# Expert stage in blocks of 256 rows: up products of 256 columns, four load buffers, up part one block ahead

### What does this kernel compute?

```python
    logits = jnp.einsum('btd,ed->bte', x, router_w)
    expert_ids = jnp.argmax(jax.nn.softmax(logits, axis=-1), axis=-1)
    mask = jax.nn.one_hot(expert_ids, E, dtype=x.dtype)      # E = 8
    h = jnp.einsum('btd,edh->ebth', x, expert_fc)            # 128 -> 512
    h = jnp.square(jax.nn.relu(h))
    out_e = jnp.einsum('ebth,edh->ebtd', h, expert_proj)     # 512 -> 128
    output = jnp.einsum('ebtd,bte->btd', out_e, mask)
    ...
    x = x + gb * ffn(h)
```

### What was edited?

The number of rows in a block becomes 256 and the number of blocks 40. A load brings 256 rows as two halves of 128 into one of four buffers, not 128 rows into one of eight. The up products stream 256 columns with each piece of weights; the down products are done for each half. Relu, square, splits, sums and gates act on both halves in one instruction, and two scatters send them. The transposes run two blocks ahead, not three, and the up products one ahead, not two. On VectorE the finish of a block comes after the splitting of the next block's activations, where it came before it. The core of the diff:

```diff
 WORD = 4
-UP_AHEAD = 2
+UP_AHEAD = 1
+LD = 4
...
     NTOK = NB * N
-    CAP = NTOK + P
-    NBLK = NT + E - 1 + (-(NT + E - 1)) % BR
+    RB = 2 * P
+    CAP = NTOK + RB
+    NBLK = NTOK // RB + E - 1 + (-(NTOK // RB + E - 1)) % BR
     W = 3 * D + 4
...
     NOBODY = float(4 * NTOK)
-    rows_dram = nc.dram_tensor("routed_rows", (E * CAP + P, W), F32, kind="Internal").ap()
+    rows_dram = nc.dram_tensor("routed_rows", (E * CAP + RB, W), F32, kind="Internal").ap()
     mod_dram = nc.dram_tensor("mod_rows", (NB, 6 * D), F32, kind="Internal").ap()
...
         past_j = free[:, E * NBLK:2 * E * NBLK].rearrange("p (e j) -> p e j", e=E)
-        relu = free[:, 4 * HID:6 * HID].rearrange("p (k h) -> p k h", k=2)
-        act2 = free[:, 6 * HID:8 * HID].rearrange("p (k h) -> p k h", k=2)
+        relu = free[:, 0:4 * HID].rearrange("p (k h) -> p k h", k=2)
+        act2 = free[:, 4 * HID:8 * HID].rearrange("p (k h) -> p k h", k=2)
         row_f = sb("row_f", [P, NBLK])
...
         free = probs[:].rearrange("p r n -> p (r n)")
-        b_in = free[:, 0:BR * W].rearrange("p (k w) -> p k w", k=BR)
-        act2_lo = rest[:].rearrange("p r n -> p (r n)")[:, 0:2 * HID].rearrange("p (k h) -> p k h", k=2)
-        hT = sb("hT", [P, 2, P])
-        hT_lo = sb("hT_lo", [P, 2, P], BF16)
-        y_s = sq[:, 0:2 * D].rearrange("p (k d) -> p k d", k=2)
-        y_g = sq[:, 2 * D:4 * D].rearrange("p (k d) -> p k d", k=2)
-        y_fin = qkv[:].rearrange("p a n -> p (a n)")[:, 0:4 * D].rearrange("p (k d) -> p k d", k=4)
-        tok_i = sb("tok_i", [P, 4, 1], U32)
+        b_in = free[:, 0:LD * 2 * W].rearrange("p (k h w) -> p k h w", k=LD, h=2)
+        act2_lo = rest[:].rearrange("p r n -> p (r n)")[:, 0:4 * HID].rearrange("p (k h) -> p k h", k=2)
+        hT = sb("hT", [P, 2, RB])
+        hT_lo = sb("hT_lo", [P, 2, RB], BF16)
+        y_s = sq[:, 0:4 * D].rearrange("p (k h d) -> p k h d", k=2, h=2)
+        y_g = sb("y_g", [P, 2, 2, D])
+        y_fin = qkv[:].rearrange("p a n -> p (a n)")[:, 0:8 * D].rearrange("p (k h d) -> p k h d", k=LD, h=2)
+        tok_i = sb("tok_i", [P, LD, 2], U32)
...
             def load(j, k):
-                wait(sp, f_yf, j + 1 - BR)
+                wait(sp, f_yf, j + 1 - LD)
                 base = sp.value_load(row_tab[0:1, bass.ds(j, 1)] if not isinstance(j, int) else row_tab[0:1, j:j + 1],
                                      min_val=0, max_val=E * CAP)
-                sp.dma_start(b_in[:, k, :], rows_dram[bass.ds(base, P), :]).then_inc(f_ld[k], 16)
+                sp.dma_start(b_in[:, k % LD, :, :],
+                             rows_dram[bass.ds(base, RB), :].rearrange("(h p) w -> p h w", p=P)).then_inc(f_ld[k % LD], 16)
...
             ends = nc.values_load_multi_w_load_instructions(
-                fill_i[0:1, :], engines=[mybir.EngineType.SP], min_val=0, max_val=E * CAP - P)[1]
+                fill_i[0:1, :], engines=[mybir.EngineType.SP], min_val=0, max_val=E * CAP - RB)[1]
             for e in range(E):
-                sp.dma_start(rows_dram[bass.ds(ends[e], P), :], filler[:]).then_inc(f_fill, 16)
+                sp.dma_start(rows_dram[bass.ds(ends[e], RB), :].rearrange("(h p) w -> p h w", p=P),
+                             filler[:].rearrange("p (o w) -> p o w", o=1).broadcast_to([P, 2, W])).then_inc(f_fill, 16)
             sp.wait_ge(f_map, MAP_STEPS)
...
                 wait(act, f_hL, j - 1)
-                a.copy(hT[:, k % 2, :], ps_o[:, k % 2, 0:P]).then_inc(f_hT, 1)
+                a.copy(hT[:, k % 2, :], ps_o[:, k % 2, 0:RB]).then_inc(f_hT, 1)
...
                 wait(act, f_sq, j - 1)
-                a.activation(relu[:, k % 2, :], ps_s[:, 0, k % 2, :], ACT.Relu).then_inc(f_rl, 1)
+                a.activation(relu[:, k % 2, :], ps_s[:, k % 2, :, :].rearrange("p a n -> p (a n)"), ACT.Relu).then_inc(f_rl, 1)
...
-            run_blocks(act, (copy_hT, 3), (do_relu, UP_AHEAD), (square, UP_AHEAD))
+            run_blocks(act, (copy_hT, 2), (do_relu, UP_AHEAD), (square, UP_AHEAD))
...
-                wait(dve, f_sc[k % 4], 4 * (j - k % 4))
-                wait(dve, f_ld[k], 16 // BR * (j - k) + 16)
-                v.tensor_copy(tok_i[:, k % 4, :], b_in[:, k, TOK:TOK + 1])
+                q = k % LD
+                wait(dve, f_sc[q], 32 // LD * (j - q))
+                wait(dve, f_ld[q], 16 // LD * (j - q) + 16)
+                v.tensor_copy(tok_i[:, q, :], b_in[:, q, :, TOK])
                 wait(dve, f_D, j + 1)
...
-                v.tensor_reduce(y_s[:, k % 2, :], bank[:, 0:2 * D].rearrange("p (two d) -> p d two", two=2),
+                v.tensor_reduce(y_s[:, k % 2, :, :], bank[:].rearrange("p (h two d) -> p h d two", h=2, two=2),
                                 AX_X, ALU.add).then_inc(f_ys, 1)
                 wait(dve, f_ys, j + 1)
-                v.tensor_tensor(y_g[:, k % 2, :], y_s[:, k % 2, :], b_in[:, k, 2 * D:3 * D], ALU.mult).then_inc(f_yg, 1)
+                v.tensor_tensor(y_g[:, k % 2, :, :], y_s[:, k % 2, :, :], b_in[:, q, :, 2 * D:3 * D], ALU.mult
+                                ).then_inc(f_yg, 1)
                 wait(dve, f_yg, j + 1)
-                v.tensor_tensor(y_fin[:, k % 4, :], y_g[:, k % 2, :], b_in[:, k, D:2 * D], ALU.add).then_inc(f_yf, 1)
-
-            run_blocks(dve, (split_hT, 3), (finish, 0), (split_act, UP_AHEAD))
+                v.tensor_tensor(y_fin[:, q, :, :], y_g[:, k % 2, :, :], b_in[:, q, :, D:2 * D], ALU.add
+                                ).then_inc(f_yf, 1)
+
+            run_blocks(dve, (split_hT, 2), (split_act, UP_AHEAD), (finish, 0))
...
-                wait(pe, f_ld[k], 16 // BR * (j - k) + 16)
+                q = k % LD
+                wait(pe, f_ld[q], 16 // LD * (j - q) + 16)
                 wait(pe, f_hT, j - 1)
-                te.transpose(ps_o[:, k % 2, 0:P], b_in[:, k, 0:D], ident[:]).then_inc(f_T, 1)
+                for h in range(2):
+                    last = te.transpose(ps_o[:, k % 2, h * P:(h + 1) * P], b_in[:, q, h, 0:D], ident[:])
+                last.then_inc(f_T, 1)
...
                         wc = w[:, bass.ds(e + c4 * P, P)]
-                        te.matmul(ps_s[:, 0, k % 2, c4 * P:(c4 + 1) * P], wc, top(hT[:, k % 2, :]),
-                                  start=(n == 0), stop=False)
-                        last = te.matmul(ps_s[:, 0, k % 2, c4 * P:(c4 + 1) * P], wc, hT_lo[:, k % 2, :],
-                                         start=False, stop=(n == 1))
+                        o = ps_s[:, k % 2, c4 // 2, (c4 % 2) * RB:(c4 % 2 + 1) * RB]
+                        te.matmul(o, wc, top(hT[:, k % 2, :]), start=(n == 0), stop=False)
+                        last = te.matmul(o, wc, hT_lo[:, k % 2, :], start=False, stop=(n == 1))
                 last.then_inc(f_F, 1)
...
                 for c4 in range(HC):
-                    cols = slice(c4 * P, (c4 + 1) * P)
                     w = pj_flat[:, bass.ds(2 * e + c4 * 2 * D, 2 * D)]
-                    for n, g2 in enumerate((top(act2[:, k % 2, :])[:, cols], act2_lo[:, k % 2, cols])):
-                        last = te.matmul(bank[:, 0:2 * D], g2, w, start=(c4 == 0 and n == 0),
-                                         stop=(c4 == HC - 1 and n == 1))
+                    for h in range(2):
+                        cols = slice(c4 * RB + h * P, c4 * RB + (h + 1) * P)
+                        for n, g2 in enumerate((top(act2[:, k % 2, :])[:, cols], act2_lo[:, k % 2, cols])):
+                            last = te.matmul(bank[:, h * 2 * D:(h + 1) * 2 * D], g2, w,
+                                             start=(c4 == 0 and h == 0 and n == 0),
+                                             stop=(c4 == HC - 1 and n == 1), skip_group_check=True)
                 last.then_inc(f_D, 1)
-            run_blocks(pe, (turn_rows, 3), (up, UP_AHEAD), (down, 0), group=load_experts)
+            run_blocks(pe, (turn_rows, 2), (up, UP_AHEAD), (down, 0), group=load_experts)
 # ---- launch: one core; inputs and outputs as the reference has them ----
```

More of the change, by code:

```diff
@@ L261, in build @@
         f_fill = sem("blocks_filled")
-        f_ld = [sem(f"block_loaded_{k}") for k in range(BR)]
+        f_ld = [sem(f"block_loaded_{k}") for k in range(LD)]
         f_T = sem("block_transposed")
@@ L273, in build @@
         f_yf = sem("y_finished")
-        f_sc = [sem(f"out_scattered_{k}") for k in range(4)]
+        f_sc = [sem(f"out_scattered_{k}") for k in range(LD)]
         def wait(eng, s, v):
@@ L442, in _ @@
                     load(BR * i + k, k)
-            for k in range(4):
-                sp.wait_ge(f_sc[k], 4 * NBLK)
+            for k in range(LD):
+                sp.wait_ge(f_sc[k], 32 * NBLK // LD)
         @block.gpsimd
@@ L545, in _ @@
             for k in range(PR):
-                pool.dma_start(rows_dram[E * CAP + k * P // PR:E * CAP + (k + 1) * P // PR, :],
-                               filler[k * P // PR:(k + 1) * P // PR, :]).then_inc(s_sc[k], 16)
```

(15 more changed lines are left out.)

### What did one profiled run look like?

How to read it: one execution, slowest core, us unless ns; L and a number is a source line. 1 busy time by engine, 2 the same in 40 slices (tenths; PEclk the granted TensorE clock), 3 DMA queues, 4 the chain that set the end, 5 groups by cost and what they waited for, 6 DMA issues and landing times. The chain is left out here.

```text
span 1488.5 us, 41245 instructions
## 1 busy us (share of the span) xinstructions
PE 1320.8 (89%) x13443; PEld 972.6 (65%) x13444; DVE 1252.6 (84%) x2806; ACT 917.2 (62%) x1575; POOL 798.9 (54%) x652
## 2 busy tenths in 40 slices
PE   3588999999999999999999999999999997389886
PEld 1256677676766666767676667666767775377775
DVE  4689899989898979898989798989898886477776
ACT  2366666666666666766666667666666663155554
POOL 3444465656565646565656465656564655143333
PEclk6599999999999999999999999999999998599998
DMA  2322221212121212121212111212120101333331
GB/s 55 60 61 54 54 58 35 56 30 52 35 60 30 53 29 54 31 53 35 56 30 57 29 51 34 52 35 56 30 58 18 34 19 37 122 107 98 98 102 53
DMA packets 138375, 77.19 MB, mean 52 GB/s; under 512 B 93721, under 2 KB 131758, under 8 KB 138176
## 3 DMA queue, kind: packets, MB, share of 16 engines
q1 hardware_dynamic: 131520, 57.58, 17.0%
q0 software_dynamic: 6656, 17.12, 3.2%
HBM read 34.96 MB, written 19.25 MB: 36 GB/s over the span
## 5 line engine op out<-in xcount | busy, mean ns | idle before, releaser
L610 ACT ACTIVATE probs<-ps_s 128x1024 f32<-128x1024 f32 x512 | 524.5, 1025 | 340.3 <-PE ps_s L1042 331.0
L842 DVE TENSOR_TENSOR rest<-probs 128x1024 bf16<-128x1024 f32 x512 | 639.8, 1252 | 13.9 <-issue 6.8
L1042 PE MATMUL ps_s<-q_T,k_T 128*128 128x512 f16 x2048 | 529.6, 381 | 4.5 <-DMA q_T<-qs 3.3
L1157 PE MATMUL ps_o<-v_hl,probs 128*128 128x129 bf16 x4096 | 521.4, 220 | 12.9 <-DVE rest L842 7.1
L1160 PE MATMUL ps_o<-v_hl,rest 128*128 128x129 bf16 x4096 | 521.0, 220 | 0.2 <-issue 0.2
L1157 PEld LDWEIGHTS ps_o<-v_hl,probs 128*128 128x128 bf16 x4096 | 399.1, 98 | 93.6 <-DVE rest L842 30.0
L1160 PEld LDWEIGHTS ps_o<-v_hl,rest 128*128 128x128 bf16 x4096 | 401.4, 98 | 52.2 <-issue 0.8
L479 POOL TENSOR_TENSOR o_sum<-o_raw 128x256 f32<-128x256 f32 x128 | 132.9, 1038 | 321.1 <-ACT o_raw L636 320.5
L1042 PEld LDWEIGHTS ps_s<-q_T,k_T 128*128 128x128 f16 x2048 | 192.1, 100 | 131.1 <-issue 4.6
L474 POOL TENSOR_TENSOR rq<-zz,power 128x10 f32<-128x10 f32 x64 | 179.0, 2797 | 56.3 <-DVE zz L745 56.3
L459 POOL DMA_INDIRECT out_dram<-qkv,tok_i x72 | 70.7, 982 | 127.4 <-DVE qkv L1006 123.3
(11 more groups left out here) (162 smaller groups left out, 1879.9 us busy)
## 6 DMA issues: line engine op xcount, KB each, us to landing
probs<-routed_rows SPq DMA_DIRECT2D x72, 194.0 KB, 2.4
x_in<-in_L_attn_x_dram SPq DMA_DIRECT2D x66, 64.0 KB, 1.9
x_res<-in_L_attn_x_dram SPq DMA_DIRECT2D x64, 64.0 KB, 1.8
pay<-mod_rows SPq DMA_DIRECT2D x64, 64.0 KB, 3.0
pj_in<-n_L_ffn_expert_proj_dram SPq DMA_DIRECT2D x8, 256.0 KB, 4.0
fc_sb<-in_L_ffn_expert_fc_dram SPq DMA_DIRECT2D x8, 256.0 KB, 4.0
routed_rows<-filler SPq DMA_DIRECT2D x8, 194.0 KB, 3.3
rows_f<-mod_rows SPq DMA_DIRECT2D x8, 192.0 KB, 3.2
```

Source lines behind the costliest of these rows:

```text
L610: a.activation(probs[:, k % RING, :], ps_s[:, k % 2, :, :].rearrange("p k n -> p (k n)"), ACT.Exp).then_inc(s_exp, 1)
L842: v.tensor_tensor(rest[:, s % RING, :], pr, top(pr), ALU.subtract).then_inc(s_rest, 1)
L1042: last = te.matmul(ps_s[:, s2 % 2, jc, :], k_T[:, kp, part, ch * P:(ch + 1) * P], q_T[:, kp, half, h, :], start=(part == 0), stop=(part == 1))
L1157: te.matmul(o, top(probs[:, s1 % RING, :])[:, cols_], vv, start=(jj == 0 and jc == 0 and it % 2 == 0), stop=False, skip_group_check=True)
```

### What were the times without the change?

| | us |
|---|---|
| time, median of 3 runs (lowest to highest) | 1487.92 (1487.08 to 1490.17) |
| the profiled execution: its time / its span | 1490.59 / 1488.5 |
| first transposes of the expert stage, from the span's start | 1291.8 |
| PE busy | 1320.8 (89%) |
| DVE busy | 1252.6 (84%) |
| ACT busy | 917.2 (62%) |

### What was predicted before the run?

The prediction expected the ring of load buffers to bind: 40 turns x 5.75 = 230 us, less 6 for early loads, plus 4 for filling and draining, 228 against 180, 48 us slower. It predicted 1535 us, range 1508 to 1562.

### Faster or slower?

Change in run time: +4.5%.

The changed kernel takes 1555.78 us (median of 4 runs, 1550.53 to 1561.34) against 1488.36 before: a ratio of 1.0453, 95% interval 1.0403 to 1.0502. It is 67 us slower. Its four runs lie in two pairs, 1550.5 and 1551.2 us at a mean granted clock of 0.97, 1560.4 and 1561.3 us at 0.94, and the profile is of the slowest.

What follows compares the result with a forecast made beforehand.

Steps and rivals of the forecast that it cites:

- the ring of four load buffers: Expert stage: each load waits until the block four turns back is finished; expected to bind, 228 us against 180.
- The reload closes a loop over two turns, 11.5 us long: Expert stage: from up product through finish, load, transposes and next up product takes 11.5 us, 5.75 a turn.
- The standstill: Expert stage: TensorE stands still for some 1.4 us of each turn.
- The place of the finish on VectorE counts: VectorE, expert stage: a block's finish, behind the next block's split, ends 5.2 us after the up product.
- A load of 388 KB lands in 3.1 us: Expert stage loads, issued by SyncE: 388 KB estimated to land in 3.1 us, against 2.4 for 194 KB.
- Standstills lower the clock, but only at the upper end of the range: TensorE, expert stage: standstills may lower the granted clock, 0.91 in some stretches already; counted only as the upper end, 1562 us.
- 4 us for a longer filling and draining of the pipeline: Start and end of the expert stage: longer filling and draining of the pipeline adds 4 us.
- TensorE alone would need 4.2 to 4.5 us a turn, so that without the loop the time would be about 1480 us: Expert stage, if loads arrive in time: TensorE's 4.2 us a turn and four pauses fewer give about 1480 us; faster 0.07.

### Why was the prediction right, and 21 us short?

The main cause of the 67 us is the ring of four load buffers: a load could not be issued until the block four turns back was finished, and it landed after TensorE wanted it. From 1310 to 1540 us TensorE stood still for 57.5 us, waiting for loads. With eight buffers of 256 rows and nothing else altered, the kernel took 1474.05 us, 82 us less than the changed kernel and 16 less than the kernel before. So the change is a loss of 82 us from the ring and a gain of 16 us from the rest, which lies in the blocks of 256 rows: with the old look-ahead and the old order on VectorE put back as well, the kernel took 1471.14 us, 19 less than the kernel before.

- *The reload closes a loop over two turns, 11.5 us long.* Right, at the full clock. The forecast added up relu, square, split, finish, issue, load, transposes and up product; where TensorE ran at its full clock the trace showed 11.4 to 11.7 us. Link by link: relu to split 3.3 us (3.35 forecast), finish 1.7 (1.65), from finish to issue 0.8 (0.87), the load 3.3 (3.1), transposes and up product 2.3 (2.3). That the sum fits so well is partly luck: the terms up to the end of the finish add up to 5.0 us, and 5.2 went into it, which made up for a load put 0.2 too short; and the 2.3 was taken as half of a TensorE turn of 4.5 us, which measured 3.75. The standstill was put at 1.4 us of each turn; from 1310 us on the trace shows 2.6 to 4.0 us in every second turn and at most 0.4 in the others.
- *The place of the finish on VectorE counts.* Right. With the finish put back before the split and nothing else altered, the loop was about 10 us and the kernel took 1514.5 us, 41 less. By an estimate, 18 loops that are each shorter by 1.54 us (11.5 less 9.96) make 28 of these; the clock, which showed 1.00 from 1320 to 1500 us, is what is left for most of the rest, and no run separates the two.
- *A load of 388 KB lands in 3.1 us.* It took 3.3; 194 KB took 2.4 before. The Trainium skill, page "DMA: Bandwidth & Descriptors", section "Anatomy of one DMA — SWDGE (gpsimd) path", fits a transfer issued from GpSimd by about 2.0 us and a term of the bytes; an estimate by it is 2.5 us for the small load and 2.9 for the large. These loads are issued from SyncE; the trace agrees on the small one and is 0.4 us above on the large.
- *Standstills lower the clock, but only at the upper end of the range.* This is the first step that was too small. They lowered it all through the stage: 0.74 to 0.91 of the full clock in every stretch of 20 us from 1300 to 1540 us (0.91 to 1.00 in the kernel before, from 1300 to 1460 us), with 1.2 GHz after standstills of about 3 us. Most loops held products at half rate: after the long standstill, transposes and up product took 3.1 to 4.2 us in 15 loops of 18, not 2.3. The loops, without the first and the last, took 12.6 us on average in the profiled execution, not 11.5. With twelve unused products added to each turn, ahead of the wait for the load, the clock showed 1.00 in nine of those twelve stretches, the loop was 11.6 us from 1340 us on, and the kernel took 1546.14 us, about 10 less. The Trainium skill, page "TensorE: Matmul & The Clock Gate", section "HAM oscillation — how this bites in real kernels", describes this pattern, a wait for a transfer in each pass of a loop that lets the clock fall before the next pass; the trace agrees, with 0.74 in the slowest stretch.
- *4 us for a longer filling and draining of the pipeline.* This is the second step that was too small; it was 12.8. The first relu came 8.5 us later, with filler rows that landed in 5.5 us where it was 3.3, and first transposes at 1297.4 us, not 1291.8; the drain was 4.3 us longer.
- *TensorE alone would need 4.2 to 4.5 us a turn, so that without the loop the time would be about 1480 us.* With eight buffers, and so without the loop, it was 3.75 us a turn, 3.89 with the pauses, and 1474 us. That 1480 came so near is partly luck: the turn was put too long, and the start and the drain, 12 us longer than before in that run too, too short.

The two undersized terms, some 10 us of clock and 9 us of start and drain, are most of what separates 1535 from 1555.78. The first is the less certain: the kernel with the unused products is 10 us below the median of the changed kernel's runs, and 4 us below the fastest of them. What was not tried is a change of the start alone; its 8.5 us are read from the traces. The look-ahead shortened to one was not a cause: with eight buffers, the old look-ahead and the old order on VectorE the kernel took 1471.14 us, 3 us from that of eight buffers alone.

### What carries over to other kernels?

A ring of buffers is measured in turns, not in bytes: four buffers of 256 rows hold as much as eight of 128, but give the reload half as many turns, and the work that frees a buffer, the transfer and the work that needs it must fit between. Here four buffers, with the transposes two blocks ahead, left two turns, 7.5 us at TensorE's 3.75 us a turn, for a loop of 11.5 us; eight buffers leave six. Add up that loop link by link from the rows, with each length as it will be after the change; here it came out right to 0.2 us, as long as TensorE ran at its full clock. Then ask what the standstills do to TensorE's clock inside that same loop, and count it in the sum, not in the range.

### What did the runs show of the hardware?

- More work on TensorE made the kernel faster: 480 unused products of 256 columns, about 1.3 us of work a turn, took 10 us off the median, because the granted clock stayed at 2.4 GHz (1.00 from 1340 to 1520 us). Standstills of 0.3 to 1.2 us in every turn, as in the run with the finish put back before the split, left it there as well (1.00 from 1320 to 1500 us); 2.6 to 4.0 us in every second turn, with at most 0.4 in the others, did not (0.74 to 0.91).
- With eight buffers, where no wait for a load was left, the 16 up products of 256 columns took 1.78 us and the 16 down products of 256 columns 1.75, 0.11 us each, and the two transposes 0.22.
